# Products of a state-space mixer kept by diagonals, their gate in eight shifted rows on VectorE

## The chip, the cores and the metric

The kernel runs on one core of a Trainium2 chip. The metric is the device time of one execution in microseconds, as a median of several runs. The core has four compute engines that run their own instruction streams and meet at semaphores: TensorE (PE in the profile, with its weight loads as PEld), VectorE (DVE), ScalarE (ACT) and GpSimd (POOL). SyncE (SP) issues the DMAs. SBUF is the on-chip memory that all of them read, PSUM the accumulators that TensorE writes.

## The reference

A decoder layer on 16 sequences of 128 tokens with 256 features, all in float32: attention, a state-space mixer between heads of 8 features, and a linear layer with binarised weights, each behind a layer norm and added to the stream.

```python
x = x + attention(layernorm(x), w_qkv, w_o)                  # 16 heads of 128
x = x + xattn(ctx, ctx, layernorm(x), ssm_kernel, D, 8)
x = x + einsum('bsi,oi->bso', layernorm(x), binarised(weight)) + bias

def xattn(k, v, q, ssm_kernel, D, head_dim):                 # here k = v = ctx
    B, HD, L = k.shape; H = HD // head_dim
    kv = einsum('bhil,bhjl->bijhl', k_, v_)                  # products of two of the 8 rows
    y = causal_convolution(kv, ssm_kernel[h])                # by FFT in the reference
    out = y + kv * D[h]
    return einsum('bijhl,bhil->bjhl', out, q_)               # gate by q and sum over i
```

`x` is (16, 128, 256): in `xattn` the 128 tokens are the 16 heads of 8 rows and the 256 features are the length L. Since k and v are both the context, the product of rows i and j is that of j and i: 36 of the 64 products are enough. The gate needs all 64: for each j the sum over i of out[i, j] q[i].

## The kernel before

**Groups and steps.** The 16 sequences are worked in four groups of four (`first`, a loop over two `middle`, `last`), and a group in 16 steps, one attention head each. In step t TensorE projects Q and K of head t, multiplies the weighed values of head t-3 by the output matrix (`output_product`), forms the scores of head t-1 (`scores`), the column sums of head t-2 (`column_sums`) and V of head t. ScalarE and VectorE do the softmax and the splitting of numbers into a high and a low part between (`row_max`, `exps`, `divide`, `probs_high`, `probs_low`, `weigh`, `vals_high`, `vals_low`). Each engine's stream is an order written out by hand; nothing is reordered.

**The bank for everything else.** One PSUM bank, `bank_x`, serves all work that isn't attention, in places (step, slot) that the tables OWN, FORMER and LATE give to uses (L54 to L68). In TensorE's stream slot 0 lies behind Q, slot 1 behind K, slot 2 behind the output product and ahead of the scores, slot 3 behind V. The context of a group is transposed at (7, 0) and (7, 1) of that group; GpSimd makes the 36 products per head in four parts (`products`, L376, in its steps 10, 11, 13 and 14); TensorE convolves them by a Toeplitz matrix (`convolve`, L947), the first at (10, 2); ScalarE copies the result to `conv`. In the next group follow, for these sequences: the second layer norm, its transposes (`ln2`, at (5, 0) and (5, 2)), the gate, the sums over i, the transposes back (`back`), the third layer norm and the linear layer. What is left after the last group runs as the kind `after` (`finish` on VectorE, L782).

**The gate and the sums.** The triangle is kept by rows: product (i, j) with j >= i lies at OFF[i] + j - i. `gate_part` (L226) writes the full 8 x 8 square of one sequence as `[n, j, i]` in 15 instructions: eight with i fixed (parts 0 and 1), seven with j fixed (part 2). VectorE gates sequences 0 and 2, GpSimd 1 and 3. VectorE then sums over i by `tensor_reduce`, two halves per sequence (`mix`, L650). MIX_EARLY, MIX_LATE and GATE_POOL (L70 to L74) deal these out over the steps: an early piece comes in VectorE's stream ahead of `row_max`, a late one behind `weigh`. The squares of sequences 0 and 2 share their memory, `kv_mem`, with the products `kv` of the running group, so that `products` part 0 waits for six of the eight sums (L380). In `after` the odd sequences are not summed by VectorE but by TensorE, whose 16 matmuls with the identity per sequence (each is two records of the trace) read the square at a stride of eight (`back_and_sum`, L933).

Of the kernel before, what the change touches and what calls it, by code (L numbers as in the profile page):

```python
# [25 lines left out]
ALU = mybir.AluOpType  # L26
# [4 lines left out]
def decoder_layer(nc, x, ctx_in, w_qkv, w_o, ssm, skip, w_lin, bias, out):  # L31
    P = 128
# [14 lines left out]
    OFF = [i * CI - i * (i - 1) // 2 for i in range(CI)]  # L47
# [42 lines left out]
    with ctx:  # L90
# [28 lines left out]
        inputs = sb("inputs", [2, NB, DM])  # L119
        x_in, ctx_sb = inputs[:, 0], inputs[:, 1]  # L120
        xT_hi = sb("xT_hi", [KC, TOK], FR)
        xT_lo = sb("xT_lo", [KC, TOK], FR)
        qk = sb("qk", [2, 2, TOK])
# [11 lines left out]
        kv_mem = sb("kv_mem", [2 * KC * QH * NB * TRI])  # L135
        kv = kv_mem[:, :].rearrange("p (r c h b t) -> p r c h b t", r=2, c=KC, h=QH, b=NB)
        conv = sb("conv", [KC, CH, NB, TRI])


        def as_gated(flat):  # L140
            return flat.rearrange("p (n j i) -> p n j i", j=CI, i=CI)
        gated0 = as_gated(kv_mem[:, 0:KC * CH * CI * CI])
        gated1 = sb("gated1", [KC * CH, CI, CI])

        gated2 = as_gated(inputs[:, :, :, :].rearrange("p r b n -> p (r b n)"))
        GATED = {"middle": [gated0, gated1, gated0, gated1], "last": [gated0, gated1, gated0, gated1],
                 "after": [gated0, gated1, gated0, gated2]}
# [5 lines left out]
        ln2_T = sb("ln2_T", [KC, CH, NB, CI])  # L153
        ln3_hi = sb("ln3_hi", [KC, TOK], FR)
        ln3_lo = sb("ln3_lo", [KC, TOK], FR)
        y = sb("y", [NB, DM])
# [7 lines left out]
        flat0 = gated1[:, :, :, :].rearrange("p n j i -> p (n j i)")  # L164
# [49 lines left out]
        gated_ready, mix_ready = [sem("gated_ready0"), sem("gated_ready1")], sem("mix_ready")  # L214
# [11 lines left out]
        def gate_part(eng, kind, b, part):  # L226

            pc = conv[:, :, :, b].rearrange("p c h t -> p (c h) t")
            qc = ln2_T[:, :, :, b].rearrange("p c h i -> p (c h) i")
            o = GATED[kind][b]  # L230
            if part < 2:
                for i in (range(3), range(3, CI))[part]:
                    last = eng.tensor_tensor(o[:, :, i:CI, i], pc[:, :, OFF[i]:OFF[i] + CI - i],  # L233
                                             qc[:, :, i:i + 1].to_broadcast([P, KC * CH, CI - i]), ALU.mult)
            else:
                for j in range(CI - 1):
                    last = eng.tensor_tensor(o[:, :, j, j + 1:CI], pc[:, :, OFF[j] + 1:OFF[j] + CI - j],
                                             qc[:, :, j + 1:CI], ALU.mult)
            return last
# [115 lines left out]
        def _(pool):  # L355
# [20 lines left out]
            def products(kind, g, q):  # L376

                if q < 2:
                    pool.wait_ge(x_read, bank_turn(kind, g, ("ctx", 1)))
                    if q == 0 and kind != "first":  # L380
                        pool.wait_ge(mix_ready, 8 * (g - 1) + 6)
# [4 lines left out]
                for i in range(CI):  # L386
# [4 lines left out]
                last.then_inc(kv_ready, 1)  # L391

            def gate(kind, g, b, part):

                if part == 0:
                    pool.wait_ge(x_read, bank_turn(kind, g, ("ln2", b // 2)))
                    if b == 3 and kind != "after":
# [667 lines left out]
```

## Time and profile before

| | us |
|---|---|
| median of 3 runs | 598.6 (596.58 to 599.14) |
| the profiled execution | 598.62 |
| its span in the trace | 596.6 |
| PE busy | 551.0 (92%) |
| DVE busy | 395.7 (66%) |
| ACT busy | 319.6 (54%) |
| POOL busy | 202.6 (34%) |

A row of the trace gives a start and a duration in microseconds from the start of the span, the engine, the line of the kernel, the operation, what it writes and reads, and how many instructions are merged into it (x8). In brackets stands the idle time of the engine before it and who ended it. Matmuls overlap, so the distance of starts tells more than durations. PEclk is the granted clock of TensorE, where 1.00 is 2.4 GHz and 0.50 is 1.2 GHz.

### The profile page before, as it was taken

The numbers are of one execution on the slowest core, as the hardware profiler recorded it, in microseconds if no ns is written. First come the engines' busy times: TensorE is split into PE (matmuls) and PEld (weight loads), VectorE is DVE, ScalarE is ACT, GpSimd is POOL, SyncE is SP. The second block draws the span as 40 slices with busy tenths as digits, with TensorE's granted clock in tenths as the row PEclk, the third lists the DMA queues.
The fourth block names the chain that finished last, engine by engine and source line by source line (L and its number), as shares of the span: only waits on it lengthen the run. The fifth ranks groups of instructions, "written<-read, shape, count | busy, mean of one in ns | idle before, by whom it ended". The sixth has DMA issues, their size and how long they took to land.

```text
span 596.6 us, 9940 instructions
## 1 busy us (share of the span) xinstructions
PE 551.0 (92%) x3272; PEld 485.7 (81%) x3272; DVE 395.7 (66%) x789; ACT 319.6 (54%) x954; POOL 202.6 (34%) x324
## 2 busy tenths in 40 slices
PE   3999999999998999999998999999998899997294
PEld 2788889898887789898887789898887789886193
DVE  6466565555678885645778984655669885655964
ACT  3666666655556565555565565646565565654100
POOL 4433476320143355300133454300024554003831
PEclk9999999999998999999998999999999999999686
DMA  8898442032321322133221322123221222200001
GB/s 254 285 304 315 151 154 85 36 107 72 106 71 58 91 65 71 36 110 100 95 83 35 105 70 70 35 73 107 96 77 40 71 70 71 91 18 1 0 1 35
DMA packets 42821, 55.44 MB, mean 93 GB/s; under 512 B 3328, under 2 KB 26272, under 8 KB 42656
## 3 DMA queue, kind: packets, MB, share of 16 engines
q1 hardware_dynamic: 42784, 54.97, 28.4%
q8 instruction: 20, 0.33, 0.2%
q14 instruction: 17, 0.14, 0.1%
HBM read 44.45 MB, written 12.61 MB: 96 GB/s over the span
## 4 chain that ended last, share of the span: by engine, by line
PE 66%; DVE 21%; ACT 6%; issue 3%; DMA 1%; POOL 1%; SPq 0%; DVEq 0%; ACTq 0%
PE bank_s L882 7%; DVE kv_mem L233 5%; PE bank_o L833 4%; PE bank_o L835 4%; PE bank_o L834 4%; PE bank_q L833 3%; PE bank_q L835 3%; PE bank_q L834 3%; PE bank_v L834 3%; PE bank_v L833 3%; PE bank_v L835 3%; PE bank_k L835 3%; PE bank_k L833 3%; PE bank_k L834 3%; PE bank_x L954 3%
## 5 line engine op out<-in xcount | busy, mean ns | idle before, releaser
L481 ACT ACTIVATE probs<-bank_s,neg_max 128x128 f32<-128x128 f32 x256 | 90.6, 367 | 116.3 <-DVE neg_max L609 116.3
L373 POOL TENSOR_TENSOR rstd<-veps,minus_half 128x2 f32<-128x2 f32 x24 | 19.1, 794 | 207.9 <-DVE veps L587 207.9
L390 POOL TENSOR_TENSOR kv_mem<-ctx_T 128x256 f32<-128x256 f32 (+7 forms) x128 | 63.5, 532 | 72.8 <-PE bank_x L956 38.7
L609 DVE TENSOR_REDUCE neg_max<-bank_s 128x4 f32<-128x512 f32 x64 | 44.1, 689 | 63.8 <-PE bank_s L882 63.7
L833 PE MATMUL bank_o<-wo_hi,vals_hi 128*128 128x256 f32 x256 | 74.6, 291 | 9.9 <-DVE vals_lo L637 9.9
L625 DVE TENSOR_TENSOR probs_lo<-probs,probs_hi 128x512 fp32r<-128x512 f32 x64 | 51.9, 811 | 44.1 <-ACT probs_hi L489 43.8
L637 DVE TENSOR_TENSOR vals_lo<-v_sb,vals_hi 128x512 fp32r<-128x512 f32 x64 | 45.9, 717 | 41.0 <-ACT vals_hi L499 41.0
L835 PE MATMUL bank_o<-wo_hi,vals_lo 128*128 128x256 f32 x256 | 72.5, 283 | 0.0
L834 PE MATMUL bank_o<-wo_lo,vals_hi 128*128 128x256 f32 x256 | 72.3, 282 | 0.0
L882 PE MATMUL bank_s<-qk 128*128 128x128 f32 x512 | 69.3, 279 | 0.6 <-ACT probs L481 0.6
L882 PEld LDWEIGHTS bank_s<-qk 128*128 128x128 f32 x512 | 64.5, 196 | 1.1 <-issue 1.0
L833 PEld LDWEIGHTS bank_o<-wo_hi,vals_hi 128*128 128x128 f32 x256 | 48.5, 190 | 14.7 <-DVE vals_lo L637 13.5
L489 ACT ACTIVATE probs_hi<-probs 128x512 fp32r<-128x512 f32 x64 | 40.5, 632 | 32.8 <-DVE probs L620 32.1
L233 POOL TENSOR_TENSOR gated<-conv,ln_T 128x256 f32<-128x256 f32 (+7 forms) x56 | 33.9, 650 | 59.3 <-ACT ln_T L538 32.5
L833 PE MATMUL bank_q<-xT_hi,w_hi 128*128 128x512 f32 x128 | 52.3, 409 | 1.1 <-POOL w_lo L368 1.1
L481 ACT ACTIVATION_READ_ACCUMULATOR probs<-bank_s,neg_max 128x1 f32 x256 | 52.2, 204 | 0.0
L833 PE MATMUL bank_k<-xT_hi,w_hi 128*128 128x512 f32 x128 | 52.1, 407 | 0.0
L833 PE MATMUL bank_v<-xT_hi,wv_hi 128*128 128x512 f32 x128 | 50.7, 396 | 0.0
L835 PE MATMUL bank_q<-xT_hi,w_lo 128*128 128x512 f32 x128 | 50.6, 395 | 0.0
L834 PE MATMUL bank_q<-xT_lo,w_hi 128*128 128x512 f32 x128 | 50.4, 394 | 0.0
L835 PE MATMUL bank_k<-xT_hi,w_lo 128*128 128x512 f32 x128 | 50.3, 393 | 0.0
L834 PE MATMUL bank_v<-xT_lo,wv_hi 128*128 128x512 f32 x128 | 50.3, 393 | 0.0
(110 smaller groups left out, 1351.3 us busy)
## 6 DMA issues: line engine op xcount, KB each, us to landing
w_hi<-split_weights SPq DMA_DIRECT2D x48, 256.0 KB, 2.6
w_lo<-split_weights SPq DMA_DIRECT2D x48, 256.0 KB, 2.9
w_raw<-in_L_attn_w_qkv SPq DMA_DIRECT2D x32, 128.0 KB, 2.9
split_weights<-w_hi SPq DMA_DIRECT2D x16, 256.0 KB, 2.8
split_weights<-w_lo SPq DMA_DIRECT2D x16, 256.0 KB, 3.1
inputs<-in_x SPq DMA_DIRECT2D x8, 256.0 KB, 3.7
gated<-in_L_attn_w_qkv SPq DMA_DIRECT2D x8, 256.0 KB, 4.1
gated<-in_L_attn_w_o SPq DMA_DIRECT2D x8, 256.0 KB, 5.4
```

What stands on the lines that cost most here:

```text
L233: last = eng.tensor_tensor(o[:, :, i:CI, i], pc[:, :, OFF[i]:OFF[i] + CI - i], qc[:, :, i:i + 1].to_broadcast([P, KC * CH, CI - i]), ALU.mult)
L373: nc.gpsimd.tensor_tensor(rstd[:, k, 2 * s:2 * s + 2], veps[:, k, 2 * s:2 * s + 2], minus_half[:, 0:2], ALU.pow).then_inc(ln_rstd[k], 1)
L390: last = nc.gpsimd.tensor_tensor(o, k_i.to_broadcast([P, KC, QH * NB, CI - i]), k_j, ALU.mult)
L481: last = nc.scalar.activation(probs[:, b], bank_s[:, b * SEQ:(b + 1) * SEQ], ACT.Exp, bias=neg_max[:, h % 2, b:b + 1], accum_out=row_sum[: ...
L489: nc.scalar.activation(probs_hi[:, h % 2], probs[:, :, :], ACT.Copy).then_inc(probs_hi_ready, 1)
L609: nc.vector.tensor_reduce(out=neg_max[:, h % 2], in_=bank_s[:, :].rearrange("p (b k) -> p b k", b=NB), op=ALU.max, axis=AX.X, negate=True) ...
L625: nc.vector.tensor_tensor(probs_lo[:, h % 2], probs[:, :, :], probs_hi[:, h % 2].bitcast(F32), ALU.subtract).then_inc(probs_lo_ready, 1)
L637: nc.vector.tensor_tensor(vals_lo[:, :], v_sb[:, h % VBUF], vals_hi[:, :].bitcast(F32), ALU.subtract).then_inc(vals_lo_ready, 1)
L833: nc.tensor.matmul(out_, a_hi, b_hi, start=start, stop=False)
L834: nc.tensor.matmul(out_, a_hi, b_lo, start=False, stop=False)
L835: return nc.tensor.matmul(out_, a_lo, b_hi, start=False, stop=stop)
L882: last = nc.tensor.matmul(bank_s[:, s], qk[:, 0, r, s], qk[:, 1, r, s], start=True, stop=True)
```

## The change

The triangle is kept by diagonals: product (i, i+d) lies at DIAG[d] + i, in `kv` and in `conv`. The transposed input of the gate, `ln2_T`, is stored with its first four rows repeated behind the eighth (12 per head). The gate of a pair of sequences is then written as eight planes `[s, n, j]`, where plane s holds for each j the product with i = j + s mod 8: planes 0 to 3 in one instruction, planes 5 to 7 in two instructions each, plane 4 in one. VectorE does this for all sequences; GpSimd's gates are gone. The sum over i is three additions of planes (8 to 4, 4 to 2, 2 to 1). The pieces are dealt out from late in step 4 to early in step 10. The second normalisation goes to late in step 3, its transposes to (4, 0) and (4, 2). The planes of a pair fill 4096 elements of a memory `shared` with `kv`, and `products` part 0 waits for all sums. In `after` TensorE sums the planes of pair 0, 32 matmuls with contiguous columns, and VectorE those of pair 1. `x_in`, the context's input and `qk` lie together in `arena`, and `y` takes the memory of `w_raw`.

```diff
+    DIAG = [0, 8, 16, 24, 32, 29, 22, 15]
+    WRAP = CI + CI // 2
-    FORMER = {(5, 0): ("ln2", 0), (5, 2): ("ln2", 1), (10, 3): ("back", 0),
+    FORMER = {(4, 0): ("ln2", 0), (4, 2): ("ln2", 1), (10, 3): ("back", 0),
...
-    MIX_EARLY = {5: [("gate", 0, 0), ("gate", 0, 1)], 6: [("mix", 0, 0)], 7: [("mix", 0, 1)], 8: [("gate", 2, 2)],
-                 9: [("mix", 2, 1)], 10: [("mix", 3, 1)]}
-    MIX_LATE = {5: [("gate", 0, 2)], 6: [("mix", 1, 0), ("mix", 1, 1)], 7: [("gate", 2, 0), ("gate", 2, 1)],
-                8: [("mix", 2, 0)], 9: [("mix", 3, 0)]}
-    GATE_POOL = {6: [(1, 0), (1, 1)], 7: [(1, 2)], 8: [(3, 0)], 9: [(3, 1), (3, 2)]}
+    MIX_EARLY = {5: [("mul", 0, 1)], 6: [("add", 0, 0)], 7: [("add", 0, 2), ("mul", 1, 0)], 8: [("mul", 1, 1)],
+                 9: [("add", 1, 0)], 10: [("add", 1, 2)]}
+    MIX_LATE = {4: [("mul", 0, 0)], 5: [("mul", 0, 2)], 6: [("add", 0, 1)], 8: [("mul", 1, 2)], 9: [("add", 1, 1)]}
...
+        def gate_part(kind, p, part):
+
+            pc = conv[:, 2 * p:2 * p + 2].rearrange("p b c h t -> p (b c h) t")
+            q = ln2_T[:, 2 * p:2 * p + 2].rearrange("p b c h i -> p (b c h) i")
+            o = GATED[kind][p].rearrange("p s n j -> p n s j")
+            NPAIR = 2 * KC * CH
+            if part == 0:
+                turned = bass.AP(q.tensor, q.offset, [list(q.ap[0]), [WRAP, NPAIR], [1, CI // 2], [1, CI]])
+                return nc.vector.tensor_tensor(o[:, :, 0:4], pc[:, :, 0:32].rearrange("p n (s j) -> p n s j", j=CI),
+                                               turned, ALU.mult)
+            if part == 1:
+                for r in (1, 2, 3):
+                    nc.vector.tensor_tensor(o[:, :, CI - r, 0:r], pc[:, :, DIAG[CI - r]:DIAG[CI - r] + r],
+                                            q[:, :, CI - r:CI], ALU.mult)
+                    last = nc.vector.tensor_tensor(o[:, :, CI - r, r:CI], pc[:, :, DIAG[r]:DIAG[r] + CI - r],
+                                                   q[:, :, 0:CI - r], ALU.mult)
+                return last
+            half = pc[:, :, 32:36]
+            twice = bass.AP(half.tensor, half.offset, [list(half.ap[0]), list(half.ap[1]), [0, 2], [1, 4]])
+            return nc.vector.tensor_tensor(o[:, :, 4].rearrange("p n (r j) -> p n r j", r=2), twice,
+                                           q[:, :, 4:12].rearrange("p n (r j) -> p n r j", r=2), ALU.mult)
...
                     if q == 0 and kind != "first":
-                        pool.wait_ge(mix_ready, 8 * (g - 1) + 6)
+                        pool.wait_ge(mix_ready, 2 * g)
...
-                for i in range(CI):
-                    k_i = ctx_T[:, :, q * QH:(q + 1) * QH, :, i:i + 1].rearrange("p c h b i -> p c (h b) i")
-                    k_j = ctx_T[:, :, q * QH:(q + 1) * QH, :, i:CI].rearrange("p c h b i -> p c (h b) i")
+                for d in range(CI):
+                    k_i = ctx_T[:, :, q * QH:(q + 1) * QH, :, 0:CI - d].rearrange("p c h b i -> p c (h b) i")
+                    k_j = ctx_T[:, :, q * QH:(q + 1) * QH, :, d:CI].rearrange("p c h b i -> p c (h b) i")
...
-            def gate(kind, g, b, part):
...
+            def multiply(kind, g, p, part):
 
                 if part == 0:
-                    dve.wait_ge(x_read, bank_turn(kind, g, ("ln2", b // 2)))
+                    dve.wait_ge(x_read, bank_turn(kind, g, ("ln2", p)))
+                    if p == 1 and kind == "after":
+                        dve.wait_ge(scores_done, g * HEADS)
+                    elif p == 1:
+                        dve.wait_ge(mix_ready, 2 * (g - 1) + 1)
+                last = gate_part(kind, p, part)
                 if part == 2:
+                    last.then_inc(gated_ready, 1)
+
+            def add_up(kind, g, p, part):
+
+                o = GATED[kind][p].rearrange("p s n j -> p s (n j)")
+                n = 2 * (g - 1) + p
+                if part == 0:
+                    dve.wait_ge(gated_ready, n + 1)
+                    nc.vector.tensor_tensor(o[:, 0:4], o[:, 0:4], o[:, 4:8], ALU.add).then_inc(added, 1)
+                    return
...
-                    if kind != "first" and t == 4:
-                        ln_normalise(1, g - 1, x2, 0)
-                        ln_normalise(1, g - 1, x2, 1)
...
+                    if kind != "first" and t == 3:
+                        ln_normalise(1, g - 1, x2, 0)
+                        ln_normalise(1, g - 1, x2, 1)
...
+            def sum_up(g, p):
+
+                pe.wait_ge(gated_ready, 2 * (g - 1) + p + 1)
+                products = GATED["after"][p].rearrange("p s n j -> p s (n j)")
+                for k in range(2 * KC):
+                    for r in range(CI):
+                        last = nc.tensor.matmul(bank_x[:, k * P:(k + 1) * P], products[:, r, k * P:(k + 1) * P],
+                                                ident[:, :], start=r == 0, stop=r == CI - 1)
+                return last
```

## Rows read from the trace of the kernel before

**Rows 1.** The page: busy time of TensorE, and its clock in 40 slices.
```profile
PE 551.0 (92%) x3272; PEld 485.7 (81%) x3272; DVE 395.7 (66%) x789; ACT 319.6 (54%) x954; POOL 202.6 (34%) x324
...
PEclk9999999999998999999998999999999999999686
```
**Rows 2.** Waits: who waited for whom, us in total, times, longest.
```profile
POOL kv_mem L390 <- DVE ln L653: 34.1, 3, 11.5
...
PE bank_o L833 <- DVE vals_lo L637: 9.9, 6, 2.1
```
**Rows 3.** Timeline of TensorE, groups 1 and 3: start, us, engine, line, operation.
```profile
166.90 1.05 PE L882 MATMUL bank_s<-qk 128*128 128x128 f32 x8
...
174.69 1.06 PE L882 MATMUL bank_s<-qk 128*128 128x128 f32 x8
...
208.64 1.05 PE L882 MATMUL bank_s<-qk 128*128 128x128 f32 x8
...
214.10 0.28 PE L833 MATMUL bank_o<-wo_hi,vals_hi 128*128 128x256 f32 x1
...
215.51 0.41 PE L954 MATMUL bank_x<-kv_mem,toeplitz 128*128 128x144 f32 x2
...
216.24 1.05 PE L882 MATMUL bank_s<-qk 128*128 128x128 f32 x8
...
438.70 1.05 PE L882 MATMUL bank_s<-qk 128*128 128x128 f32 x8
...
486.96 1.05 PE L882 MATMUL bank_s<-qk 128*128 128x128 f32 x8
```
**Rows 4.** Windows: length, busy PE, PEld, DVE, ACT, POOL, granted clock, DMA, GB/s.
```profile
183.20:187.00 3.80, 3.80 (x20) 3.71 (x19) 2.19 (x4) 1.12 (x2) 0.00 (x0) 0.56 0.01 2
564.70:568.70 4.00, 4.00 (x17) 4.00 (x18) 4.00 (x8) 0.00 (x0) 4.00 (x8) 0.50 0.00 0
570.00:572.90 2.90, 2.87 (x13) 2.67 (x12) 2.87 (x7) 0.00 (x0) 0.01 (x1) 1.00 0.00 0
```
**Rows 5.** Timeline of VectorE in steps 8 and 9 of group 1.
```profile
202.10 1.58 DVE L237 TENSOR_TENSOR kv_mem<-conv,ln_T 128x224 f32<-128x224 f32 x7
203.59 0.69 DVE L609 TENSOR_REDUCE neg_max<-bank_s 128x4 f32<-128x512 f32 x1
...
206.38 0.69 DVE L637 TENSOR_TENSOR vals_lo<-v_sb,vals_hi 128x512 fp32r<-128x512 f32 x1 [0.38 <-ACT vals_hi L499]
...
209.19 1.21 DVE L653 TENSOR_REDUCE ln<-kv_mem 128x128 f32<-128x1024 f32 x1
210.32 0.68 DVE L609 TENSOR_REDUCE neg_max<-bank_s 128x4 f32<-128x512 f32 x1
...
213.10 0.69 DVE L637 TENSOR_TENSOR vals_lo<-v_sb,vals_hi 128x512 fp32r<-128x512 f32 x1 [0.38 <-ACT vals_hi L499]
```
**Rows 6.** Timeline of GpSimd in group 1: products of the context.
```profile
210.49 7.70 POOL L390 TENSOR_TENSOR kv_mem<-ctx_T 128x256 f32<-128x256 f32 x16 [11.30 <-DVE ln L653]
...
234.56 3.16 POOL L390 TENSOR_TENSOR kv_mem<-ctx_T 128x256 f32<-128x256 f32 x8
```
**Rows 7.** Timeline of VectorE in the tail.
```profile
554.44 4.29 DVE L233 TENSOR_TENSOR kv_mem<-conv,ln_T 128x256 f32<-128x256 f32 x8 [0.51 <-ACT ln_T L538]
558.65 3.52 DVE L237 TENSOR_TENSOR kv_mem<-conv,ln_T 128x224 f32<-128x224 f32 x7
...
573.17 0.68 DVE L696 TENSOR_TENSOR x<-bank_x,x 128x512 f32<-128x512 f32 x1
...
576.00 1.67 DVE L593 TENSOR_SCALAR ln<-x,mv,rstd 128x256 f32<-128x256 f32 x2 [0.80 <-POOL rstd L373]
...
582.01 0.69 DVE L696 TENSOR_TENSOR x<-bank_x,x 128x512 f32<-128x512 f32 x1 [4.34 <-PE bank_x L942]
...
587.01 0.69 DVE L696 TENSOR_TENSOR y<-bank_x,y 128x512 f32<-128x512 f32 x1 [0.48 <-PE bank_x L835]
...
593.32 0.69 DVE L696 TENSOR_TENSOR y<-bank_x,y 128x512 f32<-128x512 f32 x1 [3.09 <-PE bank_x L835]
```

More of the change, by code:

```diff
@@ L431, in group @@
                     if kind != "first":
-                        for q, part in GATE_POOL.get(t, ()):
-                            gate(kind, g, q, part)
                         if t == 12:
@@ L516, in read_bank @@
                     if n == 0 and kind != "first":
-                        for ready in gated_ready:
-                            act.wait_ge(ready, 2 * g)
-                    o = conv[:, :, n].rearrange("p c b t -> p c (b t)")
-                    i = bank_x[:, 0:KC * NB * TRI].rearrange("p (c n) -> p c n", c=KC)
+                        act.wait_ge(gated_ready, 2 * g)
+                    o = conv[:, :, :, n].rearrange("p b c t -> p c b t")
+                    i = bank_x[:, 0:KC * NB * TRI].rearrange("p (c b t) -> p c b t", c=KC, b=NB)
                 elif what == "lin_w":
@@ L638, in vals_low @@
                                         ALU.subtract).then_inc(vals_lo_ready, 1)
-            def gate(kind, g, b, part):
+            def multiply(kind, g, p, part):
                 if part == 0:
-                    dve.wait_ge(x_read, bank_turn(kind, g, ("ln2", b // 2)))
-                    if b == 2:
-                        dve.wait_ge(mix_ready, 8 * (g - 1) + (2 if kind == "after" else 4))
-                last = gate_part(nc.vector, kind, b, part)
-                if part == 2:
-                    last.then_inc(gated_ready[0], 1)
@@ new lines, in multiply @@
+                last = gate_part(kind, p, part)
+                if part == 2:
+                    last.then_inc(gated_ready, 1)
[6 more added lines that the diff above has]
+                    return
+                before = 2 * (n - 1 if kind == "after" else n)
+                if part == 1:
+                    dve.wait_ge(added, before + 1)
+                    nc.vector.tensor_tensor(o[:, 0:2], o[:, 0:2], o[:, 2:4], ALU.add).then_inc(added, 1)
+                    return
+                dve.wait_ge(added, before + 2)
+                nc.vector.tensor_tensor(ln[:, 2 * p:2 * p + 2].rearrange("p b n -> p (b n)"), o[:, 0], o[:, 1],
+                                        ALU.add).then_inc(mix_ready, 1)
@@ L657, in mixing_piece @@
             def mixing_piece(kind, g, piece):
-                what, b, part = piece
-                (gate if what == "gate" else mix)(kind, g, b, part)
+                what, p, part = piece
+                (multiply if what == "mul" else add_up)(kind, g, p, part)
             def sum_x2(p, s):
@@ L797, in finish @@
                 ln_normalise(1, g - 1, x2, 1)
-                for piece in [("gate", 0, 0), ("gate", 0, 1), ("gate", 0, 2), ("mix", 0, 0), ("mix", 0, 1),
-                              ("gate", 2, 0), ("gate", 2, 1), ("gate", 2, 2), ("mix", 2, 0), ("mix", 2, 1)]:
+                for piece in [("mul", 0, 0), ("mul", 0, 1), ("mul", 0, 2), ("mul", 1, 0), ("mul", 1, 1), ("mul", 1, 2),
+                              ("add", 1, 0), ("add", 1, 1), ("add", 1, 2)]:
                     mixing_piece("after", g, piece)
@@ L931, in back_to_tokens @@
                 return last
-            def back_and_sum(g, s):
-                pe.wait_ge(mix_ready, 8 * (g - 1) + 2 * (s + 1))
-                back_to_tokens([2 * s])
-                pe.wait_ge(gated_ready[1], 2 * (g - 1) + s + 1)
-                products = GATED["after"][2 * s + 1].rearrange("p n j i -> p (n j) i")
-                for c in range(KC):
-                    for i in range(CI):
-                        last = nc.tensor.matmul(bank_x[:, DM + c * P:DM + (c + 1) * P],
-                                                products[:, c * P:(c + 1) * P, i], ident[:, :],
-                                                start=i == 0, stop=i == CI - 1)
+            def sum_up(g, p):
[5 more added lines that the diff above has]
+                                                ident[:, :], start=r == 0, stop=r == CI - 1)
                 return last
@@ L987, in write_bank @@
                 elif what == "back":
-                    if kind == "after":
-                        last = back_and_sum(g, n)
+                    if kind == "after" and n == 0:
+                        last = sum_up(g, n)
                     else:
-                        pe.wait_ge(mix_ready, 8 * g)
+                        pe.wait_ge(mix_ready, 2 * (g - 1) + (1 if kind == "after" else n + 1))
                         last = back_to_tokens(range(2 * n, 2 * n + 2))
```

75 lines of the change are left out of this document (25 added, 50 removed).

## The prediction

> **What bounds the kernel now.** I read the page first. TensorE is busy 92% of the span and its clock stands at full speed nearly throughout [rows 1], so a change on VectorE and GpSimd can only pay, or cost, where TensorE waits. The table of waits names those places: TensorE's output product waits for `vals_lo` of VectorE for 9.9 us in six places, and GpSimd's products of the context wait for VectorE's sums for 34.1 us in three places, one per group [rows 2]. The second looks harmless, since GpSimd has time; it matters for what stands behind it.
>
> The timeline of TensorE gives a clock for the steps: the start of the eight score records (L882) of each step. I call these starts S4, S5 and so on. A step with one convolution takes 7.60 us (208.64 to 216.24), of which the convolution is 0.73 (215.51 to 216.24); a plain step is thus 6.87. Step 5, with two rounds of four transposes, takes 7.79, so two rounds are 0.92. In an undelayed step the output product starts 5.46 after S (208.64 to 214.10) and S of the next step is 1.41 behind it [rows 3]. From S4 to S10 the work alone is 6 x 6.87 + 0.92 (transposes of the second normalisation) + 0.92 (of the context, in step 7) + 0.73 = 43.8. Measured are 49.34 in group 1 and 48.26 in group 3 [rows 3]; group 2 runs the loop body of group 1 and I count it as that. So the mixing, which lies in steps 5 to 10, costs TensorE 5.5 us in each of groups 1 and 2 and 4.5 in group 3. Part of the 5.5 is the clock: behind the first long wait the granted clock averages 0.56 over 3.8 us, which costs 3.8 x 0.44 = 1.7 [rows 4].
>
> The timeline of VectorE shows the cycle that sets the delay. `row_max` at 210.32 to `vals_lo` at 213.10 is 2.78 (the exponentials and `vals_hi` of ScalarE lie between). `vals_lo` at 206.38 to the end of `probs_lo` at 209.19 is 2.81. Whatever is in the early place of a step (between `probs_lo` and `row_max`) is added in full; what is in the late place (behind `weigh`) is hidden while it is below 2.78 - 1.20 = 1.58. So VectorE's own period is 5.59 + early piece, and above about 1.3 early it is longer than TensorE's 6.87 [rows 5].
>
> Last, the tail: from 554.4 VectorE works alone on the path (with GpSimd beside it) until 582.0, with TensorE's 32 + 32 records of sums of `gated` and `inputs` between the two, in 32 and 32 records [rows 7].
>
> **The change, part by part.**
>
> *Price of a VectorE piece.* In step 8, with GpSimd idle, seven rows of the gate (896 elements) took 1.49 start to start (202.10 to 203.59, the 1.58 includes the end of the last), and a reduction of 1024 elements took 1.13 (209.19 to 210.32) [rows 5]. Both fit 1.04 ns per element plus 0.08 per instruction. The new pieces per pair: product 0, one instruction of 2048 elements, 2.21; product 1, six of 1536 together, 2.08; product 2, 512, 0.61; sums of 2048, 1024 and 512: 2.21, 1.15, 0.61. That is 8.9 per pair and 17.7 per group, where VectorE does about 20 now. The bounds: at the rate of the same seven rows beside a working GpSimd (3.52 instead of 1.58, [rows 7]) each would be 2.2 times that; at two elements per cycle half. I take the uncontended price, because in steps 4 to 10 GpSimd has nothing left to do: its gates are gone.
>
> *Steps 4 to 10 of a group.* The transposes of the second normalisation move in front of S4 (they are then 0.92 of the part before, not of this). The normalisation itself, 1.4 us, goes to the late place of step 3, below the hidden 1.58. With S4 = 0: `row_max` starts at 1.10, product 0 of 2.21 in the late place pushes `vals_lo` to 1.10 + 1.20 + 2.21 = 4.51, and the output product of step 5 is not late (5.25 against 5.46). Then the early places hold 2.08, 2.21, 0.61 + 2.21 + 0.10, 2.08 and 2.21 in steps 5 to 9, 11.5 in all; all five are above 1.3, the late ones (0.61, 1.15, 0, 0.61, 1.15) are all hidden. VectorE is the slower one in every step, and `vals_lo` of step 10 starts at 4.51 + 5 x 5.59 + 11.5 = 43.96. The output product of step 10 starts 0.74 later at 44.7 and ends at 46.1, where the work alone would have brought it 3.3 earlier. So this dealing out by itself would cost TensorE less than the 5.5 of now.
>
> *The step that decides: the wait of the context's products.* `products(…, 0)` on GpSimd writes `kv`, which shares its memory with the gate's products. Now it waits for six of eight sums (L380), the sixth being the reduction at 209.19 in the early place of step 9: GpSimd starts at 210.49, takes 3.85 for its first eight (half of 7.70, [rows 6]), is done at 214.3, and the convolution at 215.51 finds it ready with 1.2 us to spare [rows 3, 6]. After the change it waits for all of the group's sums, and the last, ("add", 1, 2), stands in the early place of step 10. On TensorE the first convolution is at (10, 2), ahead of the scores of the same step. So: `vals_lo` 43.96, `probs_lo` ended 46.77, the sum ended and signalled 47.5, eight GpSimd instructions of 3.16 in all (second row of [rows 6], since VectorE then has nothing to do; 3.85 if they go as at 210.49), 50.7, and the convolution starts there and not at 46.1. Behind the waiting convolution TensorE's whole queue stands: scores, column sums, V, and through them VectorE's `row_max`. S10 is 50.7 + 0.73 = 51.4. With the 0.92 moved ahead it is 52.4 against 49.34: **+3.0** in groups 1 and 2, and +4.1 in group 3.
>
> *The clock.* TensorE idles 4.6 us there, twice the wait after which the clock fell to half [rows 3, 4]. In these sums full speed was assumed, so I add 1.6 per group (that drop's 1.7, of which a little falls on waits): +4.8 in all. Bounds: nothing, and twice that.
>
> *GpSimd's later work.* The second products follow directly and end some 4 us later, at S10 + 3.3; their first reader is a step and more behind that. The copies of `conv` and `ln2_T` on ScalarE keep their counts but for 256 elements more per half, 0.3 us, in steps in which it waits for `row_max`: nothing. The aliases of `y` and `qk` change no order of work: nothing. GpSimd's gates (8 to 9 us for a sequence) go and were on no path but this.
>
> *The tail.* Now the gate begins at 554.44 and the first `x` is summed at 573.17, the second at 582.01 [rows 7]. After: the ScalarE copy costs 0.3, so 554.7; two sets of products of 4.9 give 559.6 and 564.5; three sums with the small waits between them, 4.2, give 568.7. TensorE sums the first pair meanwhile, from 559.7, in 32 products, 64 records. Scores of the same shape take 1.05 for eight, so 0.11 apart with about 0.28 for the last one alone [rows 3]; at half clock 0.22. In the tail of now the clock stayed at 0.50 for 4 us after TensorE had resumed and was 1.00 later [rows 4], so 4.0 for the first 19 and 45 x 0.11 = 5.0 for the others: also 568.7. The first `x` then is at 568.9. From the first `x` to the end of the normalisation behind it is 576.00 + 1.67 - 573.17 = 4.5, and TensorE's transposes of the second pair fit in it, so the second `x` is at 573.4 and not 582.01: -8.6. The rest is as now, except that TensorE now idles before it: the two readouts of the end take 5.00 (582.01 to 587.01) and 6.31 (587.01 to 593.32), and the second ran at low clock; I take both low, +1.3. Tail: **-7.3**.
>
> The records that sum the stored products now read their weights at a stride of eight floats, and take 0.24 each at either clock (17 in 4.0 us at 0.50, 13 in 2.9 at 1.00, [rows 4]); after the change the columns are contiguous. The Trainium skill ("SBUF — State Buffer", the note on cachelines under "Door 1: The DMA port swizzle") says that a read which touches a new 16-byte line each time pays, so that four floats of stride are the limit. The trace agrees: 0.24 against 0.11 apart. By it the new sums run as the scores do; if it were not the stride, they would stay at 0.24.
>
> *Sum.* The profiled execution took 598.62 (span 596.6 and 2.0 around it), the median of three is 598.60, so its time can be used as it is. 3.0 + 3.0 + 4.1 + 4.8 - 7.3 = +7.6: **606.2 us**.
>
> **The rivals.**
>
> 1. *TensorE keeps its clock* behind the convolution's wait (as it did in group 3 behind the same wait at which it fell in group 1): 606.2 - 4.8 = 601.4. Against it: the new idle time is twice as long.
>
> 2. *The sums by stored products are not faster*: 64 records of 0.235 from 559.7 end at 574.7, the second `x` comes at 579.4, tail -1.3: 612.2. For it: nothing but that the fp32 weight path was never seen with other memory; against it the 0.11.
>
> 3. *The other side: VectorE's pieces stay inside its slack.* If one instruction over 2048 elements in short rows runs at better than one element per cycle, an early piece is 1.1 to 1.3 and TensorE waits nowhere in steps 5 to 9. The wait for the products then remains alone: `probs_lo` ends 6.7 after S9, the sum 7.2, the products 10.4, against 6.1 for the convolution: 4.3. S4 to S10 becomes 43.8 + 4.3 + 1.6 = 49.7 against 49.34, +0.4, +0.4 and +1.4, the tail gets 3 shorter still: about 592. It decides at pieces of 1.3 us. Against it: no two-input row of the trace beats 1.04 ns per element.
>
> 4. *Short rows cost.* If the new patterns (rows of eight, an overlapping read) run at the 2.2 times of the contended rows, the early places grow by 13.8 per group, the tail's gain is gone: 598.6 + 3 x (4.9 + 13.8) and more, 650.
>
> **How the numbers follow.** About 3 us, 0.5%, is what a measurement of this kernel can tell from no change. My forecast gets 0.55 (603 to 610), rival 1 0.15, rival 2 0.13, rival 3 0.10, rival 4 0.07, mostly in milder form (a fifth dearer gives 613 or so). Faster by over 0.5% (below 595.6) is rival 3 and a little of rival 1: 0.12. Within 0.5%: most of rival 1, 0.14. Slower: 0.74. The range of 597 to 614 leaves out rival 3 and the heavy part of rival 4.
>
> **What would show it.** Each step: a gap on TensorE of 4 to 5 us ahead of L954's first convolution in step 10 of groups 1, 2 and 3, released by GpSimd, whose first product starts right behind the last sum of step 10; the granted clock at one half behind it; smaller gaps for `vals_lo` in steps 6 to 10, the largest in step 8 (1.6); VectorE's new instructions at 2.2 us for 2048 elements; in the tail records of 0.11 at full clock, and the second `x` some 8.6 us nearer to the start of the gate. The forecast is wrong if the last sum lands before TensorE is through the output product of step 10, or if the large instructions are much dearer or cheaper than one element per cycle.

## The result and the profile after

The changed kernel takes 610.12 us (median of 4 runs, 606.12 to 610.77) against 598.87 us of the kernel before (4 runs): a ratio of 1.017, 95% interval 1.0144 to 1.0196. It is slower by 1.7%, on the side and inside the range that were forecast; the forecast of 606.2 was 3.9 us too low. The profiled execution has a span of 609.0 us against 596.6.

The page of the kernel after, busy times and TensorE's clock in 40 slices.

```profile
PE 553.4 (91%) x3272; PEld 484.3 (80%) x3272; DVE 379.7 (62%) x726; ACT 320.8 (53%) x954; POOL 135.3 (22%) x204
...
PEclk9999999999999979999999989999999997999885
```

Its table of waits (us in total, times, longest):

```profile
POOL shared L395 <- DVE ln L658: 159.5, 3, 53.4
...
PE bank_x L955 <- POOL shared L395: 13.8, 3, 4.7
```

VectorE has 16 us less to do and GpSimd 67 us less than in [rows 1], and the kernel is slower all the same. GpSimd now waits 53 us at a time for VectorE's last sum, where it waited up to 11.5 [rows 2]. That alone would cost nothing, since GpSimd has no other work there. The second wait is the new one: TensorE waits three times, once per group, for GpSimd's products, and three slices of the clock show a 7 or an 8 where they showed a 9.

The timeline of TensorE in group 1, from the scores of step 4 to those of step 10.

```profile
168.82 1.06 PE L887 MATMUL bank_s<-arena 128*128 128x128 f32 x8
...
219.76 0.85 PE L955 MATMUL bank_x<-shared,toeplitz 128*128 128x144 f32 x2 [4.56 <-POOL shared L395]
...
221.36 1.92 PE L887 MATMUL bank_s<-arena 128*128 128x128 f32 x8
```

The timeline of GpSimd, its only work in these steps:

```profile
216.34 6.69 POOL L395 TENSOR_TENSOR shared<-ctx_T 128x256 f32<-128x256 f32 x16 [53.05 <-DVE ln L658]
```

VectorE's pieces in the same group, among the rows of its own work: product 0, then from step 9 on.

```profile
171.11 2.28 DVE L232 TENSOR_TENSOR shared<-conv,ln_T 128x2048 f32<-128x2048 f32 x1
...
207.78 2.28 DVE L650 TENSOR_TENSOR shared<-shared 128x2048 f32<-128x2048 f32 x1
209.99 0.69 DVE L601 TENSOR_REDUCE neg_max<-bank_s 128x4 f32<-128x512 f32 x1
210.59 0.68 DVE L625 TENSOR_TENSOR v_sb<-bank_c,v_sb 128x512 f32<-128x512 f32 x1
211.19 1.21 DVE L655 TENSOR_TENSOR shared<-shared 128x1024 f32<-128x1024 f32 x1
212.76 0.69 DVE L629 TENSOR_TENSOR vals_lo<-v_sb,vals_hi 128x512 fp32r<-128x512 f32 x1 [0.36 <-ACT vals_hi L492]
...
215.57 0.68 DVE L658 TENSOR_TENSOR ln<-shared 128x512 f32<-128x512 f32 x1
223.32 0.69 DVE L601 TENSOR_REDUCE neg_max<-bank_s 128x4 f32<-128x512 f32 x1 [7.06 <-PE bank_s L887]
```

The chain can be read across: the last sum at 215.57, GpSimd's first product at 216.34, the convolution at 219.76, and VectorE's own `row_max` at 223.32, which had waited 7.06 us for the scores behind the convolution. In [rows 3, 5, 6] the same chain was: sum at 209.19, product at 210.49, convolution at 215.51 without a wait.

Five stretches of the kernel after: three behind the convolutions' waits, two in the tail (columns as in [rows 4]).

```profile
218.35:225.17 6.82, 5.41 (x19) 4.97 (x20) 1.38 (x2) 1.54 (x8) 4.68 (x12) 0.50 0.01 2
361.75:365.10 3.35, 3.35 (x15) 3.35 (x16) 0.02 (x1) 0.41 (x1) 3.12 (x8) 0.50 0.00 0
501.70:508.45 6.75, 5.42 (x20) 4.97 (x21) 1.38 (x2) 1.58 (x8) 4.50 (x12) 0.50 0.00 0
579.20:583.50 4.30, 4.30 (x20) 4.30 (x21) 4.30 (x8) 0.00 (x0) 0.00 (x0) 0.50 0.01 4
583.60:588.60 5.00, 5.00 (x45) 4.86 (x44) 4.50 (x4) 0.00 (x0) 0.00 (x0) 1.00 0.00 0
```

Where the 12.4 us of the two spans went, all from starts of scores: from step 3 to step 10, the groups 1 to 3 took 56.21, 56.14 and 55.13 and now take 60.34, 60.25 and 60.78, +13.9 in all. From step 10 to 11 they took 9.32 each and now 11.09, 10.26 and 11.14, +4.5. From the last scores to the end 63.0 became 55.9, -7.1. The first group is 1.0 longer.

### The profile page after: what moved, and what is told of

It is laid out like the page before. It is cut to its first block, busy times and chain, and to the rows that moved or that the text cites. A ratio compares the mean times of both kernels' runs of the same rounds, so it can differ in the third digit from the quotient of the medians.

```text
span 609.0 us, 9756 instructions
## 1 busy us (share of the span) xinstructions
PE 553.4 (91%) x3272; PEld 484.3 (80%) x3272; DVE 379.7 (62%) x726; ACT 320.8 (53%) x954; POOL 135.3 (22%) x204
## 4 chain that ended last, share of the span: by engine, by line
PE 61%; DVE 14%; ACT 9%; issue 8%; POOL 3%; DMA 3%; SPq 1%; DVEq 0%; ACTq 0%; POOLq 0%
PE bank_s L887 7%; ACT probs L474 4%; PE bank_o L839 4%; PE bank_o L837 3%; PE bank_o L838 3%; PE bank_q L837 3%; PE bank_q L839 3%; PE bank_q L838 3%; PE bank_v L838 3%; PE bank_v L837 3%; PE bank_v L839 3%; PE bank_k L837 3%; PE bank_k L839 3%; PE bank_k L838 3%; PE bank_x L955 3%
## 5 line engine op out<-in xcount | busy, mean ns | idle before, releaser
L395 POOL TENSOR_TENSOR shared<-ctx_T 128x256 f32<-128x256 f32 (+7 forms) x128 | 63.2, 529 | 197.4 <-DVE ln L658 159.5
L617 DVE TENSOR_TENSOR probs_lo<-probs,probs_hi 128x512 fp32r<-128x512 f32 x64 | 48.7, 761 | 44.5 <-ACT probs_hi L482 44.2
L887 PE MATMUL bank_s<-arena 128*128 128x128 f32 x512 | 70.1, 282 | 0.6 <-ACT probs L474 0.6
L887 PEld LDWEIGHTS bank_s<-arena 128*128 128x128 f32 x512 | 65.4, 198 | 1.1 <-issue 1.0
L530 ACT ACTIVATE conv<-bank_x 128x288 f32<-128x288 f32 x64 | 26.5, 414 | 60.0 <-PE bank_x L957 57.7
L837 PEld LDWEIGHTS bank_o<-wo_hi,vals_hi 128*128 128x128 f32 x256 | 48.2, 188 | 12.2 <-DVE vals_lo L629 11.1
L839 PE MATMUL bank_v<-xT_hi,wv_lo 128*128 128x512 f32 x128 | 50.6, 395 | 0.0
```

Of the source, the lines that this page charges most:

```text
L395: last = nc.gpsimd.tensor_tensor(o, k_i, k_j, ALU.mult)
L530: nc.scalar.activation(o, i, ACT.Copy).then_inc(x_read, 1)
L617: nc.vector.tensor_tensor(probs_lo[:, h % 2], probs[:, :, :], probs_hi[:, h % 2].bitcast(F32), ALU.subtract).then_inc(probs_lo_ready, 1)
L837: nc.tensor.matmul(out_, a_hi, b_hi, start=start, stop=False)
L839: return nc.tensor.matmul(out_, a_lo, b_hi, start=False, stop=stop)
L887: last = nc.tensor.matmul(bank_s[:, s], qk[:, 0, r, s], qk[:, 1, r, s], start=True, stop=True)
```

## The experiments

**1. The wait alone is taken away.** The eight planes of a pair, 512 elements each, fill elements 0 to 4095 of `shared`. At the lower end `kv` lies over planes 0 to 4, and the last addition still reads planes 0 and 1. At the upper end it lies only over planes 4 to 7, which the first addition has read. (`flat0`, where weights are staged at the start, moves out of its way.)

```diff
-        kv_mem = shared[:, 0:KV]
+        kv_mem = shared[:, PRODUCTS // 2:]
-        flat0 = shared[:, KV:]
+        flat0 = shared[:, 0:PRODUCTS // 2]
-                        pool.wait_ge(mix_ready, 2 * g)
+                        pool.wait_ge(added, 4 * (g - 1) + 3)
```

Expected:

> The kernel after, with kv at elements 2048 to 4351 of the shared memory instead of 0 to 2303, so that it overlaps only the planes that the first addition reads last, and GpSimd's first products waiting for that first addition of pair 1 (early in step 9) instead of for the last (early in step 10). If the wait for the last sum is what costs (my theory): the idle time of TensorE of 4.6 us ahead of the first convolution goes in groups 1 to 3 (13.8 in all), and with it the low clock behind it (7.0 in all by the stretches behind it), so 610 - 21 = 589 us. If VectorE's large pieces in steps 5 to 9 are the cost and the wait only shows it (rival): the time stays within 3 us of 610, and the gap turns up at the next output products. If GpSimd beside VectorE's additions makes both slow: GpSimd's eight products take 3.9 instead of 3.2 and the addition 1.2 becomes 2: still below 592.

Measured: 589.82 us, ratio to the kernel before 0.9837 (0.9807 to 0.9867). TensorE in group 1:

```profile
214.46 0.51 PE L955 MATMUL bank_x<-shared,toeplitz 128*128 128x144 f32 x2
215.30 1.05 PE L887 MATMUL bank_s<-arena 128*128 128x128 f32 x8
```

And GpSimd:

```profile
209.09 9.55 POOL L395 TENSOR_TENSOR shared<-ctx_T 128x256 f32<-128x256 f32 x16 [46.91 <-DVE shared L650]
```

The convolution carries no wait, the clock stays at 1.00 through all three groups, and the score distances of step 11 are back at 9.31. Three lines turn +1.7% into -1.6%, so the wait and what follows from it cost about 20 us. The rival, that VectorE's large pieces are what makes the kernel slower, falls. The way is narrow: GpSimd's first eight products took 5.3 us beside VectorE's additions and not the 3.9 that I allowed, and they ended only just before the convolution started (about 214.4 against 214.46).

Where the 10 us against the kernel before come from is read from the same distances as above. From step 3 to step 10 the groups take 55.4, 55.4 and 55.8, in all only 1.0 us less than in the kernel before; step 11 is as it was; and from the last scores to the end it is 53.7 instead of 63.0. So nearly the whole gain lies in the tail, and some 2 us of it are the clock, which was low for a shorter time there than in the kernel after (55.9).

**2. The low clock without the wait.** TensorE is kept busy through its wait, ahead of the convolution, by adding zeros.

```diff
+                    if kind != "first" and n == 0:
+                        for _ in range(38):
+                            nc.tensor.matmul(bank_o[0][:, 0:DM], zero_r[:, :].to_broadcast([P, P]),
+                                             zero_r[:, :].to_broadcast([P, DM]), start=False, stop=False)
```

Expected:

> The kernel after, with 38 matmuls of zeros by zeros of 256 columns (0.117 us apart, 4.4 us) added to the attention output on TensorE ahead of the wait for GpSimd's first products, in groups 1 to 3: they fill the idle time and change no value. If the low clock behind the idle time costs 7 us by itself (theory): the granted clock stays at 1.00 in these groups, the distance of scores from step 10 to 11 falls from 11.1, 10.3 and 11.1 back to 9.3, and the time is 610 - 7 = 603 us. If the clock matters little because other engines bound those steps (rival): 608 to 612. The convolution itself starts at the same time as before, some 4.6 us late.

Measured: 606.67 us, ratio 1.0111 (1.0088 to 1.0133). A window across the place in group 1:

```profile
214.00:232.00 18.00, 17.67 (x125) 16.20 (x125) 7.53 (x14) 7.24 (x23) 6.70 (x16) 1.00 0.16 54
```

And TensorE's timeline at the head of the loop body in its second pass:

```profile
276.60 0.49 PE L837 MATMUL bank_q<-xT_hi,w_hi 128*128 128x512 f32 x1 [1.85 <-issue]
```

The clock stays at full in these steps, and from the scores of step 9 to those of step 11 the groups take 22.7, 22.7 and 22.7 instead of 25.2, 24.3 and 25.4: the low clock costs 6.8 us, as expected. The median fell by only 3.4, because the longer loop body brought a cost of its own: at the jump back TensorE stood 1.85 us without any wait that the profile shows, the clock then fell for 3.4 us, and the interval of scores there is 14.4 instead of 10.7. The queue that loads instructions (its packets, MB and share) was at work again in the second pass of the loop, here from 272 to 412 us and, below, from 271.5 to 278.5 around the jump:

```profile
q8 instruction: 9, 0.15, 0.4%
q8 instruction: 3, 0.05, 3.5%
```

In the kernel after it moved nothing from 272 to 412 us, and the jump back cost nothing (10.7). So code was loaded again in the second pass, and the idle time at the jump fits a wait for it. No run isolates it. The clock's price rests on the intervals.

**3. The stride of the weights, in the kernel before.** Only the view through which the tail's sums read the products is changed. So other products are summed for two of the last four sequences.

```diff
-                products = GATED["after"][2 * s + 1].rearrange("p n j i -> p (n j) i")
+                products = GATED["after"][2 * s + 1].rearrange("p n j i -> p (n j i)")
-                                                products[:, c * P:(c + 1) * P, i], ident[:, :],
+                                                products[:, (c * CI + i) * P:(c * CI + i + 1) * P], ident[:, :],
```

Expected:

> The kernel before; only in its tail the 16 matmuls per sequence that sum the stored products read their weights as 128 contiguous columns instead of 128 at a stride of eight (so for two of the four last sequences other products are summed). If the stride sets the 0.24 us per record (theory, and the note on cachelines): the records come 0.11 apart at full clock and 0.21 at half, the 32 of the second sum take 4 to 5 us instead of 7.8, and the tail is 3 us shorter, those of the first are hidden. If records of fp32 sums cost 0.24 whatever the pattern: no change.

Measured: 596.74 us in a single execution, span 594.7 against 596.6. The second sum on TensorE:

```profile
576.26 5.14 PE L942 MATMUL bank_x<-ident,inputs 128*128 128x128 f32 x32
```

Two stretches of it:

```profile
575.80:579.10 3.30, 3.30 (x16) 3.30 (x17) 2.43 (x7) 0.00 (x0) 1.92 (x2) 0.50 0.00 0
579.30:581.40 2.10, 2.10 (x19) 1.90 (x18) 0.22 (x1) 0.00 (x0) 0.00 (x0) 1.00 0.00 0
```

The 32 records took 5.1 us in place of 7.8, 0.21 each at half clock and 0.11 at full, where the strided ones took 0.24 and 0.22 [rows 4]. So the stride sets their price. Only strides of eight and one were run; where between them the cost sets in is not shown. One execution's time cannot carry 2 us; the rows can.

**4. GpSimd silent, in the kernel before.** GpSimd's gates are left out of the steps but for one small instruction per sequence, so half of the sequences of three groups are not gated.

```diff
-                last = gate_part(nc.gpsimd, kind, b, part)
+                if kind == "after":
+                    last = gate_part(nc.gpsimd, kind, b, part)
+                elif part == 2:
+                    last = nc.gpsimd.tensor_tensor(GATED[kind][b][:, :, CI - 2, CI - 1:CI],
...
```

Expected:

> The kernel before without GpSimd's gates in the steps (all but the last small instruction of each is left out, so two of four sequences of the first three groups are not gated; the tail is unchanged). VectorE's part is the same. If GpSimd beside it makes VectorE's gate slow (theory): the eight instructions of 1152 elements fall from 4.4 and 3.7 to 1.84 us and S4 to S10 from 49.3 to 44 to 45, the time to about 584. If the stride of eight in their output is the cost: they stay at 3.6 or more and so does S4 to S10. It says how much of what the change buys with its new layout was there to be had by GpSimd's silence alone.

Measured: 585.00 us in a single execution. VectorE's eight instructions of the gate in step 5 of group 1, in this kernel and then in the kernel before:

```profile
174.67 2.33 DVE L233 TENSOR_TENSOR kv_mem<-conv,ln_T 128x256 f32<-128x256 f32 x8
```

```profile
174.42 4.42 DVE L233 TENSOR_TENSOR kv_mem<-conv,ln_T 128x256 f32<-128x256 f32 x8
```

The same instructions over the same strides take half the time with GpSimd silent: 2.20 from the first start to the start of what follows, where it was 4.34. I expected 1.84; the other 0.36 are not explained. Step 4 to step 10 takes 44.0 us in all three groups. That is the bare work of 43.8 that the prediction computed: in the kernel before, VectorE's mixing cost TensorE something only because GpSimd gated beside it. The Trainium skill ("SBUF — State Buffer", "SBUF: two separate sides") has both engines compete for one pair of ports, held for a whole instruction, when VectorE reads two SBUF operands and GpSimd reads SBUF too. The trace agrees: in the kernel before the instructions start in turn, GpSimd at 174.92, VectorE at 175.28, GpSimd at 175.65, VectorE at 175.98, and VectorE's part doubled.

**5. The last sum one place earlier.** Memory and waits as in the kernel after.

```diff
-                 9: [("add", 1, 0)], 10: [("add", 1, 2)]}
+                 9: [("add", 1, 0)]}
...
-                9: [("add", 1, 1)]}
+                9: [("add", 1, 1), ("add", 1, 2)]}
```

Expected:

> The kernel after with one piece moved: the last sum of the mixing from the early place of step 10 to the late place of step 9, behind the second sum. Memory and waits stay as they are. Theory: GpSimd's products start some 3.3 us sooner, TensorE's gap ahead of the first convolution falls from 4.6 to 1 to 1.6 us, and since the clock fell only behind waits of two and more, it stays at full: 610 - 3 x 3.3 - 7 = 593 us. If the clock falls nevertheless: 600. If it isn't the order of this sum that holds GpSimd: 610.

Measured: 601.34 us (10 runs), ratio 1.0028 (1.0007 to 1.0049). The convolution on TensorE in group 1:

```profile
218.13 0.84 PE L956 MATMUL bank_x<-shared,toeplitz 128*128 128x144 f32 x2 [2.44 <-POOL shared L396]
```

The stretch behind it:

```profile
217.95:221.30 3.35, 3.17 (x15) 3.17 (x15) 0.00 (x0) 0.41 (x1) 3.35 (x9) 0.50 0.00 0
```

The direction holds, the size doesn't: I expected 593. Counted from the scores of step 4, GpSimd started 3.1 us sooner (213.43 - 169.03), but the convolution followed 4.7 us later instead of 3.4, since VectorE was now working beside it, so the wait fell to 2.4 and not to 1 to 1.6. And the clock fell behind 2.4 us of idle time in each group: in the expectation itself the bound "two and more" stood beside a sum that had the wait just under it. The branch written for a falling clock, 600, is what came.

**6. Dealt out anew, on top of experiment 1.** The pieces are cut by planes (m0 to m2 products, a0 to a2 sums; then pair, first and last plane), and the halves of `kv` are exchanged so that the first products need planes 6 and 7 only.

```diff
+    MIX_EARLY = {5: [("m1", 0, 1, 3)], 6: [("a0", 0, 0, 2)], 7: [("a1", 0, 0, 2)], 8: [("m1", 1, 1, 3)],
+                 9: [("m0", 1, 2, 3), ("a0", 1, 2, 4)], 10: [("a0", 1, 0, 2)]}
+    MIX_LATE = {4: [("m0", 0, 0, 4)], 5: [("m1", 0, 3, 4), ("m2", 0, 0, 0)], 6: [("a0", 0, 2, 4)],
+                7: [("a2", 0, 0, 0), ("m2", 1, 0, 0)], 8: [("m1", 1, 3, 4), ("m0", 1, 3, 4)],
+                9: [("m0", 1, 0, 2)], 10: [("a1", 1, 0, 2), ("a2", 1, 0, 0)]}
...
-                o = kv[:, q % 2, :, :, :, DIAG[d]:DIAG[d] + CI - d].rearrange("p c h b t -> p c (h b) t")
+                o = kv[:, 1 - q % 2, :, :, :, DIAG[d]:DIAG[d] + CI - d].rearrange("p c h b t -> p c (h b) t")
```

Expected:

> The kernel of e1_release (kv above the planes of the first pair), with VectorE's pieces cut by planes and dealt out anew: early places of 1.40, 1.15, 1.15, 1.40, 1.84 and 1.15 us in steps 5 to 10, late ones of at most 1.4 (2.21 in step 4, 1.85 in step 10), and with the two halves of kv exchanged, so that GpSimd's first products wait only for the addition of planes 6 and 7 of pair 1, still early in step 9. By the cycle of 5.59 us plus the early piece (theory) VectorE's period falls under TensorE's 6.87 in every step but 9, so the gaps for vals_lo in steps 6 to 9 (2.2 us per group in e1_release, the wait for the context's copy included) go and S4 to S10 falls from 47.6 to 43.5 to 44.5: 10 to 12 us in three groups, 589.8 - 11 = 579 us. If GpSimd's products beside VectorE's additions in steps 9 and 10 cost twice the price as the gates did (rival): half of that, 584. If the gaps have another cause (ScalarE's order): no change, 590.

Measured: 583.99 us, ratio 0.9744 (0.9720 to 0.9769). TensorE in group 1:

```profile
212.05 1.05 PE L890 MATMUL bank_s<-arena 128*128 128x128 f32 x8
...
218.16 0.65 PE L937 MATMUL bank_x<-ident,ln 128*128 128x128 f32 x4 [1.38 <-DVE ln L665]
...
223.17 1.05 PE L890 MATMUL bank_s<-arena 128*128 128x128 f32 x8
```

GpSimd's two sets of products:

```profile
205.84 5.32 POOL L407 TENSOR_TENSOR shared<-ctx_T 128x256 f32<-128x256 f32 x8 [42.83 <-DVE shared L661]
212.91 3.40 POOL L407 TENSOR_TENSOR shared<-ctx_T 128x256 f32<-128x256 f32 x8 [1.75 <-DVE shared L661]
```

Step 4 to step 10 is 43.5, the bare work and 0.6, where experiment 1 had 47.6: the cycle of 5.59 plus the early piece predicts where gaps end. Up to step 10 that is the gain of 12 us in three groups that I expected, but in all it is 6. The rival's number, 584, came, but not by its cause: the pieces beside GpSimd cost TensorE at most the 0.6 up to step 10. The gap moved one place on, and 5.4 us in three groups were given back there: the transposes back at (11, 0) wait 1.4 us for the last sum, now late in step 10, and step 11 is 11.1 instead of 9.3. GpSimd's eight products also took 5.3 us beside VectorE and 3.4 without, in time for their reader here.

**7. Two uses of the bank exchanged, on top of 6.**

```diff
-    for h, at in enumerate([(10, 2), (11, 1), (11, 2), (11, 3), (12, 0), (12, 1), (12, 2), (12, 3), (13, 2), (13, 3),
+    for h, at in enumerate([(10, 2), (11, 0), (11, 2), (11, 3), (12, 0), (12, 1), (12, 2), (12, 3), (13, 2), (13, 3),
-               (11, 0): ("back", 1), (13, 0): ("ln3", 0), (13, 1): ("ln3", 1), (14, 0): ("lin", 0), (14, 1): ("lin", 1)}
+               (11, 1): ("back", 1), (13, 0): ("ln3", 0), (13, 1): ("ln3", 1), (14, 0): ("lin", 0), (14, 1): ("lin", 1)}
```

Expected:

> The kernel of e5_dealt with the places of two uses of the shared bank exchanged: the second convolution goes to (11, 0) and the transposes back of pair 1 to (11, 1), behind K. In e5_dealt the last sum of pair 1 lies late in step 10, the transposes at (11, 0) wait 1.4 us for it in each of three groups, and the step from score to score is 11.1 where it is 9.3 otherwise. If that wait is the cause (theory): K and a convolution, 2.1 us, cover it, step 11 returns to 9.3 to 9.6, and the time is 584 - 5 = 579 us. If the copies that read the bank (ScalarE's of the convolution ahead, VectorE's of the transposes) are what makes step 11 long (rival): 583 to 585.

Measured: 581.58 us (581.25 to 581.63), ratio 0.9690 (0.9674 to 0.9706), 3.1% faster than the kernel before and the fastest of all. Step 11 is 10.36. TensorE there:

```profile
221.25 0.51 PE L958 MATMUL bank_x<-shared,toeplitz 128*128 128x144 f32 x2 [0.77 <-DVE x L704]
222.09 1.05 PE L890 MATMUL bank_s<-arena 128*128 128x128 f32 x8
```

The wait for the sum is gone, and half of its gain with it: the next use of the single bank now waits 0.8 us for VectorE's reading of the transposes, which was the rival's argument. Each theory has about half: 0.76 of the 1.8 us came back.

**8. The kernel after once more.**

> The kernel after, unchanged, beside the others on one chip: by every theory 610 us, 1.7% over the kernel before. It gives the size of the differences from one execution to the next in the first group (1.0 us longer than before in the first profile), which no theory assigns to the change.

Measured: 609.86 us, ratio 1.0165 (1.0145 to 1.0185). Gaps ahead of the convolutions 4.57, 4.57 and 4.73. The first scores of group 1 start at 146.67 (146.86 in the first profile); with the code of the kernel before at 145.87 and, in experiment 3, at 146.75. So the 1.0 us of the first group lies within what unchanged code shows.

The price of the clock differs from one execution to the next as well. Here it was low for 3.4, 3.4 and 6.8 us behind the three waits, where it was 6.8, 3.4 and 6.8 in the first profile. Steps 9 to 11 took 24.3, 24.1 and 25.2, which is 5.5 us in all above the 22.7 of experiment 2, where the first profile had 6.8.

## Why the prediction was right, and where it was off

The forecast case came true, by its mechanism. Point by point:

- *The wait that decides.* Forecast: TensorE idle 4.6 us ahead of the first convolution, once per group. Measured 4.56, 4.55 and 4.72. The step in front of it was right to the tenth: `vals_lo` of step 10 was to start 43.96 us after the step 4 scores, and started at 212.76 - 168.82 = 43.94. The convolution was to start at 50.7 and started at 50.9, 50.9 and 51.4. Experiment 1 shows it as the cause, not only as a companion.
- *VectorE's pieces.* 2.21, 1.15 and 0.61 were forecast from [rows 5]; start to start they were 2.20 (207.78 to 209.99) and 2.20 for product 0 (171.11 to 173.31), and the six small ones 2.06. Rivals 3 and 4 (cheaper or dearer short rows) are out. GpSimd's eight took 3.4 where the shortest row said 3.16.
- *Where the smaller gaps fall.* This step failed in its detail. I had 1.6 us in step 8 and nothing in step 7. Measured are 0.4, 0.9, 0.3, 0.5 and 0.6 in steps 6 to 10, and that of step 7 is not at the output product: the context's second transposes wait for ScalarE's copy of the first, which stands behind the late exponentials in ScalarE's queue. That the total still came out is partly luck, since ScalarE's order was not in the forecast; but `vals_lo` of step 10 shows that VectorE's cycle set the end, whoever TensorE waited for on the way. A slip stands beside it: the bare work ends the output product of step 10 not 3.3 us before 46.1 but 4.0, since the 0.73 of the convolution lies behind it. Nothing hangs on it. (By their own terms the sums of rivals 3 and 4 give 590.5 and 655, not 592 and 650.)
- *Without the clock* the groups were to lose 3.0, 3.0 and 4.1; the +13.9 contain 2.5 of low clock (from the convolution to the scores 1.60, 1.53 and 1.57 instead of 0.73), so 11.4 against 10.1.
- *The clock.* The term that was mis-sized. Forecast 1.6 per group, 4.8; measured 2.5 + 4.5 = 7.0 by the intervals and 6.8 by experiment 2, and 5.5 when the same kernel ran again in experiment 8. I had taken the price of [rows 4], 3.8 us at 0.56, for a wait twice as long; but after the longer wait the clock was low for 6.8 us in two of three groups, of which TensorE worked 5.4, and 3.4 in the third. All three values lie between the forecast and "twice that", the bound that I gave, and nearer to the forecast. Rival 1, that the clock holds, is out.
- *The tail.* -7.3 forecast, -7.1 measured, and by its parts: the second `x` came 8.5 us nearer to the start of the gate (8.6 forecast), and the low clock behind it cost 1.3, as forecast. The 64 records took 9.5 us for 9.0, 20 at half clock and 45 at full for 19 and 45. Rival 2 is out by this and by experiment 3: the stride was the cost.
- *The first group.* Nothing forecast, +1.0 in the profile, which experiment 8 puts down to the execution.

By spans the change costs 12.4 us where 7.6 were forecast. The 4.8 between are, but for rounding, 2.2 of clock, 1.3 in the steps of the groups without it, 0.2 of tail and 1.0 of the first group. They all point the same way, so none of these four hid another.

What the change does well is of two kinds. The tail gained 7.1 us at once. In the groups, VectorE does all the mixing in an estimated 17.7 us per group (the sum of the prediction's prices, which the rows bear out), and no longer beside GpSimd's gates; but as dealt out here that is worth only 1.0 us in three groups even when the wait is gone (experiment 1, 1.6% faster than the kernel before). Dealt out to the slack it is worth 13.5 us up to step 10, of which 5.4 are lost again in step 11 (experiment 6), and with part of these back the kernel is 3.1% faster (experiment 7). The memory that planes and `kv` share and the order of the pieces hid this, one behind the other.

## What to carry to other kernels

When a buffer is shared with another stage, look at which part of it is free first and lay the next stage over that part: here an offset and a count were worth 20 us of 610. A reader's wait is priced by what is queued behind it on the bottleneck engine, and the low clock behind the idle time comes on top, to be read from a row behind a wait as long as the one expected. Once a wait is gone, ask again where the time went: the distances by step showed that the gain was in the tail, and that the pieces had still to be dealt out anew. And an engine that is added as a helper may slow the one it helps: with GpSimd silent, VectorE's half of the gate took half the time.

## What the hardware showed unexpectedly

GpSimd and VectorE, both reading two SBUF operands, hold each other up instruction by instruction. VectorE's eight small instructions took 2.2 us alone and 4.3 beside GpSimd's, and GpSimd's eight products 3.4 alone and 5.3 beside VectorE's work. In experiment 1 VectorE's addition of 1024 elements, started at 210.13, took 1.22 as it does alone, and GpSimd's instruction started at 210.19 took 1.53 instead of 0.51; later GpSimd's started first, at 214.35, and VectorE's addition of 512, started at 214.87, took 1.10 instead of 0.68. So in these rows the one that started second was held up, and one long instruction loses less than eight short ones.

Weights of fp32 matmuls read at a stride of eight floats take 0.22 to 0.24 us per record at either clock, contiguous ones 0.11 and 0.21.

The granted clock fell behind 2.1 us of idle time in two of three groups of the kernel before and in all three when the same code ran in experiment 3, behind 2.4 and 4.6 in all, and behind the 1.85 at the jump back in experiment 2. It did not fall behind 1.4 or less in the groups of experiments 6 and 7. That is no rule for a shorter wait, though: in the tail of the kernel before it fell at 575.6 us, and since it had come back to full at 568.8 no idle time had been longer than 1.0.

```profile
572.90:575.50 2.60, 1.59 (x8) 1.59 (x9) 2.19 (x8) 0.00 (x0) 0.23 (x1) 1.00 0.03 6
576.00:578.80 2.80, 2.80 (x14) 2.80 (x13) 1.67 (x2) 0.00 (x0) 1.19 (x1) 0.50 0.00 0
```

And 38 more matmuls in a loop body brought 1.85 us of idle time without a visible wait at the jump back, together with a loading of instructions in the second pass that the shorter body did not need.
